# Two transformer layers on one core: PSUM banks written beside each step, with new step orders, in place of seven banks in strict turn

### What is the reference?

```python
x = L0_attn_x                                   # (16, 512, 128)
xn = _layernorm(x, axis=-1)
s = _L0_attn_ref(xn, Wq, Wkv, null_kv, Wout)    # 16 heads of 64, one shared key/value, a null key, causal
g = _silu(_L0_ffn_ref(xn, w_gate, w_up, w_down))# hidden 384, int weights times 1/127
x = x + s * g
xn = _layernorm(x, axis=-1)
s = _L1_attn_ref(xn, W_qkv, b_qkv, W_proj, b_proj)   # 16 heads of 8, causal
g = _silu(_L1_ffn_ref(xn, Win, bin_, W1, b1, W2, b2, Wout, bout))  # per-feature MLP 64 x 16, relu
x = x + s * g
```

### What does the change do?

The lists of steps carry a bank number after a colon (four digits for the four banks of a layer-1 step, two for `prep1`), `steps` parses them into a dictionary from step to banks, and `Flow` takes a step's bank from there and no longer counts round. Bank 7 stays with `den` and `out0`. The order of the steps within FIRST, BOTH and LAST is another too; the set of steps is the same. No instruction of a step is changed. The diff, with BOTH in full and FIRST and LAST cut:

```diff
@@ -79,53 +79,62 @@
 
 def steps(text):
 
-    return [tuple(int(x) if x.isdigit() else x for x in word.split(".")) for word in text.split()]
+    words = [word.partition(":") for word in text.split()]
+    return {tuple(int(x) if x.isdigit() else x for x in name.split(".")): tuple(int(x) for x in home) for name, _, home in words}
 
 
 FIRST = steps("""
-    ln.0 nx.0 xt.0 kv prep0.0 gate.0 vs up.0 gate.1 prep0.1 prep0.2 sm.0.0.0 sm.0.1.0 sm.0.0.1 sm.0.1.1 sm.0.0.2
-    sm.0.2.0 sm.0.2.1 sm.0.1.2 prep0.3 sm.0.2.2 sm.0.3.0 sm.0.3.1 sm.0.3.2 max.0.0 sm.0.4.0 sm.0.4.1 up.1 sm.0.5.0
...
+    ln.0 nx.0 xt.0:0 kv:1 prep0.0:2 vs:3 gate.0:4 prep0.1:5 prep0.2:6 sm.0.0.0:0 sm.0.1.0:1 sm.0.0.1:2 sm.0.0.2:3
+    sm.0.1.1:4 sm.0.2.0:5 sm.0.1.2:6 sm.0.2.1:0 sm.0.3.0:1 sm.0.3.1:2 prep0.3:3 sm.0.2.2:4 sm.0.3.2:5 max.0.0
...
 """)
 
 BOTH = steps("""
-    ln.0 nx.0 xt.0 lt kv prep0.0 rt vs norm.0 norm.1 norm.2 prep0.1 norm.3 norm.4 out0.0 gate.0 prep0.2 out0.1
-    sm.0.0.0 sm.0.1.0 norm.5 out0.2 up.0 sm.0.0.1 norm.6 sm.0.1.1 sm.0.0.2 out0.3 sm.0.1.2 out0.4 sm.0.2.0 norm.7
-    sm.0.2.1 gate.1 out0.5 sm.0.3.0 sm.0.2.2 up.1 sm.0.3.1 sm.0.3.2 out0.6 gate.2 max.0.0 up.2 out0.7 mt.0.0 sm.0.4.0
-    ln.1 prep0.3 sm.0.4.1 down st.0.0.0 st.0.1.0 nx.1 sm.0.5.0 sm.0.4.2 st.0.0.1 st.0.1.1 sm.0.5.1 sm.0.5.2 xt.1
-    st.0.0.2 st.0.1.2 sm.0.6.0 sm.0.7.0 prep0.4 prep1.0 st.0.2.0 st.0.3.0 sm.0.6.1 s1 st.0.2.1 st.0.3.1 sm.0.7.1
-    av0.0.0 sm.1.0.0 ex.0 av0.0.1 v1 ex.1 ex.2 sm.1.0.1 ex.3 st.0.2.2 st.0.3.2 prep0.5 con.0 sm.1.0.2 av0.1.0 sm.0.6.2
-    sm.0.7.2 max.1.0 av0.1.1 max.0.1 sm.0.8.0 mt.1.0 ex.4 sm.0.8.1 ex.5 mt.0.1 sm.0.8.2 sm.0.9.0 ex.6 ex.7 sm.0.9.1
-    sm.0.10.0 prep1.1 st.1.0.0 sm.0.11.0 den.0 st.1.0.1 sm.0.10.1 st.0.4.0 sm.0.9.2 sm.0.10.2 st.0.5.0 sm.0.11.1
-    st.0.4.1 sm.1.1.0 st.0.5.1 st.0.4.2 st.0.5.2 st.0.6.0 prep0.6 st.0.7.0 sm.0.11.2 max.0.2 st.1.0.2 con.1 sm.1.1.1
-    av0.2.0 av0.2.1 sm.1.1.2 prep1.2 max.1.1 mt.0.2 st.0.6.1 st.0.7.1 st.0.6.2 st.0.7.2 ffo av1.0.0 mt.1.1 sm.1.2.0
-    av1.0.1 av0.3.0 sm.1.2.1 av0.3.1 st.1.1.0 den.1 sm.0.12.0 st.1.1.1 sm.1.2.2 st.0.8.0 st.0.9.0 sm.0.13.0 st.0.8.1
-    st.0.9.1 max.1.2 st.1.1.2 sm.0.12.1 mt.1.2 sm.0.13.1 prep1.3 st.0.8.2 st.0.9.2 st.0.10.0 sm.0.12.2 av1.1.0
-    sm.1.3.0 av1.1.1 prep0.7 st.1.2.0 av0.4.0 sm.1.3.1 av0.4.1 st.0.11.0 st.1.2.1 sm.1.3.2 st.0.10.1 st.0.11.1
-    st.0.10.2 sm.0.13.2 sm.0.14.0 max.1.3 st.0.11.2 st.1.2.2 mt.1.3 sm.0.15.0 sm.0.14.1 sm.0.15.1 sm.0.14.2 sm.0.15.2
-    av1.2.0 max.0.3 av0.5.0 av1.2.1 mt.0.3 av0.5.1 st.1.3.0 den.2 st.1.3.1 st.1.3.2 st.0.12.0 st.0.13.0 st.0.12.1
-    st.0.13.1 st.0.12.2 av1.3.0 st.0.13.2 av1.3.1 st.0.14.0 tr.0 tr.1 tr.2 tr.3 st.0.15.0 st.0.14.1 st.0.15.1
-    st.0.14.2 att st.0.15.2 proj av0.6.0 av0.6.1 av0.7.0 av0.7.1 den.3 denc
+    ln.0 nx.0 xt.0:3 lt:0 kv:2 gate.0:5 rt:6 vs:4 prep0.0:1 prep0.1:3 norm.0:0 norm.1:2 norm.2:6 up.0:5 norm.3:4
+    gate.1:1 norm.4:3 out0.0 out0.1 norm.5:0 sm.0.0.0:2 prep0.2:6 sm.0.0.1:5 sm.0.1.0:4 out0.2 sm.0.0.2:1 norm.6:3
+    sm.0.1.1:0 sm.0.2.0:2 out0.3 sm.0.2.1:6 sm.0.1.2:5 norm.7:4 out0.4 sm.0.3.0:1 up.1:3 out0.5 sm.0.2.2:0 sm.0.3.1:2
+    sm.0.3.2:6 gate.2:5 max.0.0 up.2:4 out0.6 out0.7 mt.0.0:1 prep0.3:3 ln.1 sm.0.4.0:0 sm.0.5.0:2 nx.1 down:6
+    sm.0.4.1:5 st.0.0.0:4 st.0.1.0:1 st.0.0.1:3 st.0.1.1:0 sm.0.5.1:2 xt.1:4 st.0.0.2:1 st.0.1.2:3 sm.0.4.2:6
+    st.0.2.0:0 sm.0.5.2:5 sm.0.6.0:2 sm.0.6.1:1 prep1.0:34 sm.0.7.0:6 st.0.3.0:0 sm.0.6.2:5 st.0.2.1:2 s1:1 v1:3
+    st.0.3.1:0 st.0.2.2:4 prep0.4:2 sm.0.7.1:6 ex.0:5 sm.0.7.2:0 ex.1:4 ex.2:1 av0.0.0:3 sm.1.0.0:5246 max.0.1
+    st.0.3.2:0 ex.3:1 av0.0.1 sm.1.0.1:5021 av0.1.0:4 con.0:3 mt.0.1:6 av0.1.1 sm.1.0.2:5036 prep0.5:2 ex.4:1 max.1.0
+    ex.5:4 sm.0.8.0:5 sm.0.9.0:0 ex.6:3 sm.0.8.1:6 ex.7:1 prep1.1:24 mt.1.0:3 den.0 sm.0.8.2:5 st.0.4.0:1 st.0.5.0:0
+    con.1:6 sm.1.1.0:2314 st.0.4.1:0 st.0.5.1:5 st.0.4.2:6 st.0.5.2:0 sm.1.1.1:2536 st.0.6.0:0 st.0.7.0:1 st.0.6.1:4
+    st.0.7.1:0 sm.0.10.0:2 st.0.6.2:1 prep0.6:4 st.1.0.0:5013 av0.2.0:6 sm.1.1.2:2540 max.1.1 av0.2.1 st.1.0.1:1325
+    sm.0.9.1:4 sm.0.9.2:0 sm.0.11.0:6 sm.0.10.1:1 mt.1.1:3 st.0.7.2:2 st.1.0.2:4530 sm.0.11.1:2 sm.0.10.2:6 prep1.2:14
+    sm.0.11.2:5 max.0.2 av1.0.0:3 sm.0.12.0:2 av1.0.1 st.1.1.0:0614 av0.3.0:5 sm.1.2.0:3026 mt.0.2:1 av0.3.1
+    st.1.1.1:4130 sm.1.2.1:2564 den.1 st.1.1.2:1302 st.0.8.0:5 sm.0.13.0:6 sm.0.12.1:1 st.0.9.0:3 sm.1.2.2:4026
+    prep1.3:51 st.0.8.1:3 st.0.9.1:4 st.0.8.2:0 st.0.9.2:2 max.1.2 av1.1.0:6 sm.1.3.0:5341 mt.1.2:0 av1.1.1
+    st.0.10.0:2 st.0.11.0:0 sm.1.3.1:5364 st.0.10.1:2 st.0.11.1:1 st.0.10.2:0 prep0.7:2 st.1.2.0:5103 av0.4.0:6
+    sm.1.3.2:4512 av0.4.1 sm.0.13.1:0 max.1.3 st.1.2.1:3451 st.1.2.2:2603 sm.0.14.0:4 sm.0.15.0:5 mt.1.3:1 sm.0.14.1:2
+    st.0.11.2:6 sm.0.15.1:4 sm.0.12.2:0 sm.0.13.2:3 sm.0.14.2:1 sm.0.15.2:5 av1.2.0:6 max.0.3 av0.5.0:2 av1.2.1
+    mt.0.3:4 st.1.3.0:0315 av0.5.1 st.1.3.1:6403 den.2 st.1.3.2:1526 st.0.12.0:4 st.0.13.0:0 st.0.12.1:3 st.0.13.1:1
+    ffo:5 st.0.12.2:2 av1.3.0:6 st.0.13.2:4 av1.3.1 st.0.14.0:0 tr.0:3 tr.1:1 tr.2:5 st.0.15.0:2 tr.3:4 st.0.14.1:6
+    st.0.15.1:0 st.0.14.2:3 att:1 st.0.15.2:2 proj:5 av0.6.0:6 av0.6.1 av0.7.0:4 av0.7.1 den.3 denc
 """)
 
 LAST = steps("""
-    lt rt norm.0 norm.1 norm.2 norm.3 norm.4 out0.0 norm.5 out0.1 norm.6 out0.2 norm.7 out0.3 out0.4 out0.5 out0.6
-    out0.7 ln.1 nx.1 xt.1 prep1.0 v1 s1 sm.1.0.0 ex.0 ex.1 ex.2 ex.3 sm.1.0.1 con.0 ex.4 ex.5 ex.6 sm.1.0.2 max.1.0
-    ex.7 prep1.1 con.1 mt.1.0 sm.1.1.0 sm.1.1.1 st.1.0.0 sm.1.1.2 st.1.0.1 max.1.1 mt.1.1 st.1.0.2 prep1.2 av1.0.0
...
+    lt:1 rt:2 norm.0:5 norm.1:4 norm.2:3 norm.3:6 norm.4:0 out0.0 norm.5:1 out0.1 norm.6:2 out0.2 norm.7:5 out0.3
+    out0.4 out0.5 out0.6 out0.7 ln.1 nx.1 xt.1:4 prep1.0:36 v1:0 s1:1 sm.1.0.0:2543 ex.0:6 ex.1:0 ex.2:1 ex.3:2
+    sm.1.0.1:6504 con.0:1 ex.4:3 ex.5:2 sm.1.0.2:6510 ex.6:3 max.1.0 ex.7:4 prep1.1:62 con.1:5 mt.1.0:3 sm.1.1.0:1046
...
 """)
 
@@ -138,10 +147,11 @@
 
 def flow_order():
 
-    order = [(stp, 0) for stp in FIRST]
+    order = {(stp, 0): home for stp, home in FIRST.items()}
     for i in range(1, B):
-        order += [(stp, i - (stp in LATE)) for stp in BOTH]
-    return order + [(stp, B - 1) for stp in LAST]
+        order.update({(stp, i - (stp in LATE)): home for stp, home in BOTH.items()})
+    order.update({(stp, B - 1): home for stp, home in LAST.items()})
+    return order
 
 
 class Flow:
@@ -151,12 +161,12 @@
 
 
 
-    def __init__(self, order, banks, bank_filled, bank_drained):
-        self.order = order
+    def __init__(self, homes, banks, bank_filled, bank_drained):
+        self.order = list(homes)
         self.banks, self.bank_filled, self.bank_drained = banks, bank_filled, bank_drained
-        self.unit, uses, turn = {}, [0] * 8, 0
+        self.unit, uses = {}, [0] * 8
         self.lead, made = {}, [0, 0]
-        for stp, i in order:
+        for (stp, i), home in homes.items():
             kind, layer = stp[0], LEADS.get(stp[0], stp[1] if stp[0] == "xt" else None)
             if layer is not None:
                 made[layer] += 2 if kind == "prep1" else 1
@@ -171,11 +181,7 @@
                 names = [stp[:2]] if stp[2] == 0 else []
             else:
                 names = [] if kind in ("ln", "nx", "max", "denc") else [stp]
-            for name in names:
-                if kind in ("den", "out0"):
-                    b = SUMS
-                else:
-                    b, turn = turn, (turn + 1) % SUMS
+            for name, b in zip(names, (SUMS,) if kind in ("den", "out0") else home):
                 self.unit[name, i] = (b, uses[b])
                 uses[b] += 1
```

More of the change, by code:

```diff
@@ new lines @@
+    sm.0.1.1:4 sm.0.2.0:5 sm.0.1.2:6 sm.0.2.1:0 sm.0.3.0:1 sm.0.3.1:2 prep0.3:3 sm.0.2.2:4 sm.0.3.2:5 max.0.0
+    sm.0.4.0:6 sm.0.4.1:0 sm.0.5.0:1 sm.0.5.1:2 mt.0.0:3 sm.0.6.0:4 sm.0.4.2:5 up.0:3 sm.0.7.0:6 sm.0.6.1:0 sm.0.7.1:1
+    gate.1:2 sm.0.5.2:4 st.0.0.0:5 st.0.1.0:3 st.0.0.1:6 st.0.1.1:0 st.0.0.2:5 st.0.1.2:3 prep0.4:1 st.0.2.0:6
+    sm.0.6.2:0 st.0.3.0:2 st.0.2.1:5 st.0.3.1:4 st.0.2.2:3 st.0.3.2:6 prep0.5:1 sm.0.7.2:2 max.0.1 av0.0.0:0 av0.0.1
+    sm.0.8.0:5 mt.0.1:4 av0.1.0:3 sm.0.9.0:6 av0.1.1 sm.0.10.0:1 sm.0.11.0:2 sm.0.8.1:0 sm.0.9.1:4 den.0 st.0.4.0:5
@@ new lines @@
+    st.0.5.0:6 st.0.4.1:3 st.0.5.1:1 st.0.4.2:2 sm.0.8.2:0 st.0.5.2:4 sm.0.10.1:5 st.0.6.0:6 st.0.7.0:3 st.0.6.1:1
+    sm.0.11.1:2 st.0.7.1:0 st.0.6.2:4 sm.0.9.2:5 sm.0.10.2:6 prep0.6:3 sm.0.11.2:1 av0.2.0:0 max.0.2 st.0.7.2:2
+    av0.2.1 mt.0.2:4 av0.3.0:5 prep0.7:6 av0.3.1 sm.0.12.0:3 sm.0.12.1:1 den.1 st.0.8.0:2 st.0.9.0:0 st.0.8.1:4
+    st.0.9.1:6 st.0.8.2:5 st.0.9.2:3 sm.0.13.0:1 st.0.10.0:2 st.0.11.0:0 sm.0.12.2:4 sm.0.13.1:6 sm.0.14.0:5
+    sm.0.14.1:3 sm.0.13.2:1 st.0.10.1:2 sm.0.15.0:0 st.0.11.1:4 sm.0.15.1:6 st.0.10.2:2 sm.0.14.2:5 st.0.11.2:4
@@ L98 @@
+    sm.0.15.2:3 max.0.3 av0.4.0:2 av0.4.1 mt.0.3:1 av0.5.0:4 av0.5.1 up.1:0 den.2 st.0.12.0:6 st.0.13.0:5 st.0.12.1:3
```

(18 more changed lines are left out.)

### Where does the old version spend its time?

One profiled execution on the slowest core, in us unless ns is written; L12 is line 12 of the kernel. 1 busy time (PEld: TensorE's weight loads), 2 busy tenths in 40 slices (PEclk: granted clock), 3 DMA queues, 4 the chain that ended last, 5 costly groups with the idle time before them and its releaser, 6 DMA issues.

```text
span 2342.9 us, 45716 instructions
## 1 busy us (share of the span) xinstructions
PE 2149.2 (92%) x15408; PEld 1421.2 (61%) x15408; DVE 1719.6 (73%) x6303; ACT 1237.7 (53%) x2561; POOL 744.7 (32%) x940
## 2 busy tenths in 40 slices
PE   3999999999999999999999999999999999999977
PEld 2575665757557575665757556565655757566543
DVE  5578685876859688685977869588685967869554
ACT  1446466464655646466464655646465564645624
POOL 1533334232332323334232332423233233332400
PEclk9999999999999999999999999999999999999977
DMA  4221220312112021120312122031121212122000
GB/s 127 58 66 31 54 47 18 78 25 60 36 40 63 18 71 36 49 48 22 74 25 60 36 50 56 14 73 34 49 48 27 69 25 70 26 55 47 14 10 6
DMA packets 84057, 106.51 MB, mean 45 GB/s; under 512 B 12144, under 2 KB 42480, under 8 KB 83568
## 3 DMA queue, kind: packets, MB, share of 16 engines
q1 hardware_dynamic: 83824, 103.58, 18.1%
HBM read 13.36 MB, written 4.19 MB: 7 GB/s over the span
## 4 chain that ended last, share of the span: by engine, by line
PE 61%; DVE 17%; ACT 8%; issue 7%; SPq 3%; DMA 3%; POOL 1%; DVEq 0%; POOLq 0%; ACTq 0%
PE bank L1057 7%; PE bank L960 6%; PE bank L914 6%; PE bank L883 6%; DVE bank L687 6%; PE bank L915 5%; PE bank L1007 5%; PE bank L896 3%; PE bank L818 3%; PE bank L820 3%; PE bank L819 3%; DVE rowmax L687 2%; PE bank L929 2%; ACT probs L517 2%; PE bank L849 1%
## 5 line engine op out<-in xcount | busy, mean ns | idle before, releaser
L687 DVE CUSTOM_DVE_ANT_0 bank<-bank,res 128x128 f32<-128x128 f32 (+3 forms) x2048 | 944.2, 520 | 125.4 <-PE bank L883 80.2
L422 POOL TENSOR_SCALAR_AFFINE_SELECT probs<-probs 128x256 f32<-128x256 f32 x512 | 196.1, 409 | 935.1 <-ACT probs L505 935.1
L505 ACT ACTIVATE probs<-bank 128x384 f32<-128x384 f32 (+1 forms) x768 | 363.4, 546 | 66.9 <-PE bank L915 62.3
L517 ACT ACTIVATE probs<-bank 128x384 f32<-128x384 f32 (+1 forms) x768 | 335.7, 546 | 52.0 <-PE bank L929 48.7
L914 PE MATMUL bank<-q_two,k_lead 128*128 128x256 f32 (+2 forms) x1024 | 342.5, 350 | 8.0 <-DMA q_max<-max_t 6.5
L960 PE MATMUL bank<-probs,v 128*64 128x512 f32 (+3 forms) x2048 | 318.9, 443 | 0.0
L915 PE MATMUL bank<-q_max,k_rest 128*128 128x256 f32 (+2 forms) x1024 | 314.4, 323 | 0.0
L454 ACT ACTIVATE o<-bank 128x512 f32<-128x512 f32 x192 | 114.7, 597 | 341.4 <-PE bank L960 223.3
L687 DVE DVE_READ_ACCUMULATOR2_ANT rowmax<- 128x1 f32 x2048 | 285.3, 139 | 0.3
L883 PE MATMUL bank<-k_lead,q_two 128*128 128x256 f32 (+2 forms) x1024 | 274.8, 350 | 5.0 <-DMA q_max<-q_max 2.8
L435 POOL TENSOR_TENSOR key_sum<-key_sum,probs 128x512 f32<-128x512 f32 (+1 forms) x256 | 268.2, 1048 | 20.1
(11 more groups left out here) (149 smaller groups left out, 3257.9 us busy)
## 6 DMA issues: line engine op xcount, KB each, us to landing
q_two<-q_max SPq DMA_DIRECT2D x256, 128.0 KB, 2.3
q_two<-q_rest SPq DMA_DIRECT2D x256, 128.0 KB, 2.3
q_max<-q_max SPq DMA_DIRECT2D x128, 128.0 KB, 2.3
x_t<-x_dram SPq DMA_DIRECT2D x32, 256.0 KB, 3.0
q_max<-max_t SPq DMA_DIRECT2D x256, 4.0 KB
q_st<-max_t SPq DMA_DIRECT2D x256, 4.0 KB
out<-x_t SPq DMA_DIRECT2D x16, 256.0 KB, 2.3
probs<-stg_dram SPq DMA_DIRECT2D x1, 2048.0 KB, 9.7
```

Of the source, the lines that this page charges most:

```text
L422: last = nc.gpsimd.affine_select(pr[:, j], pr[:, j], [[0, 2], [1, P]], ALU.is_ge, 0.0, base=0, channel_multiplier=-1)
L505: nc.scalar.activation(probs[0][:, h % GH, a:b], ps[:, 0:b - a], ACT.Exp, scale=float(D0) ** -0.5).then_inc(drained(stp), 1)
L517: nc.scalar.activation(probs[1][:, j, a:b], ps[:, 0:b - a], ACT.Exp, scale=float(D1) ** -0.5).then_inc(drained(name), 1)
L687: last = v.tensor_tensor_reduce(ps[:, at:at + w], ps[:, at:at + w], R("maskq")[:, T - w:T], 1.0, -3e38, ALU.add, ALU.max, rowmax[layer][:, ...
```

### What were the times without the change?

| quantity | value |
|---|---|
| time, median of 3 runs (lowest to highest) | 2346.83 us (2346.68 to 2347.82) |
| profiled execution: time, span | 2344.65 us, 2342.9 us |
| TensorE busy (PE) | 2149.2 us, 92% |
| VectorE busy (DVE) | 1719.6 us, 73% |
| ScalarE busy (ACT) | 1237.7 us, 53% |
| GpSimd busy (POOL) | 744.7 us, 32% |
| mean granted TensorE clock | 0.968 of full speed |
| chain of waits, share of the span | PE 61%, DVE 17%, ACT 8%, issue 7%, SPq 3%, DMA 3% |

### What was expected?

TensorE was taken to bound the steady passes, busy 132.15 of 140 us. 15 passes x 1.9 us (1.3 bank waits, 0.6 others) = 28, plus perhaps 2 in the last pass: 2347 - 30 = 2317; predicted 2318 us, between 2290 and 2350.

### Did it help?

Change in run time: -0.29%.

The kernel after the change took 2338.77 us (median of 6 runs, 2335.59 to 2340.14), the kernel before 2346.76 us (6 runs). The ratio is 0.9971, with a 95% interval of 0.9958 to 0.9984: faster by 8 us where 29 were forecast. The time is inside the forecast range, and the sign is right; the size is not.

The account below looks back on a forecast made before the run.

Parts of the forecast that it names:

- the sign: Whole kernel: faster by over 0.2%, chance 0.70; within 0.2%, 0.10; slower by over 0.2%, 0.20.
- The bank term: TensorE's waits for rowmax, o and probs banks, 1.7 us a pass: named banks take away 1.3 us a pass.
- the premise that no engine's work changes: All engines, steady passes: the same steps run, only on other banks and in another order.
- the term for the data waits: TensorE's other idle time, 3 us or so a pass, xn and x_rest left aside: the new order wins 0.6 us a pass.
- The strongest rival: From a follow-up's forecast: mt too close behind max whatever GpSimd does, wait near 1.9 us a pass, about 2334 us; no chance given.
- The slower side: Steady passes: banks reused sooner, producers nearer users, 1.5 us of waits a pass net, about 2369 us; slower by over 0.2%, 0.20.

### Why was the prediction half right?

**The bank term nearly held, as idle time.** The forecast took 1.3 us a pass from TensorE's waits for PSUM banks that another engine had not yet drained. In three steady passes they fell from 5.1 to 1.9 us, 1.1 a pass. Both halves of the change are needed for that: banks written beside the old orders won 4 us (2341.5 us, ratio 0.9982), and the new orders with the banks in strict turn took 2475.0 us. The forecast also counted each microsecond of idle time taken from TensorE as one won, and that did not hold: with banks written beside the old orders idle time fell by 16 us, matmul time rose by 12.5, and the span fell by 3.5.

**The step that failed is the premise that no engine's work changes**, and with it the term for the data waits. The forecast put any lost time of VectorE at nothing, and took 0.6 us a pass off TensorE's waits for data, on no better ground than that the new order can shorten some. With the same instructions VectorE was busy 24.0 us longer over the run (1719.6 to 1743.6 us), and those waits for data (the ones at the head of a pass left aside, as the forecast did) grew by 1.4 us a pass in the same three passes. Some went (for the queries and keys of layer 1, for a reciprocal, for the rows of maxima), but two grew by more: the wait for max_parts, the row maxima as VectorE hands them over, from 7.5 to 32.2 us over the run, and the wait of the scores for the query transfers from 2.8 to 15.4. Idle time of TensorE ended at 196.1 us, where it had been 193.7. The 8 us that were measured came as shorter matmul time, 2149.2 to 2139.9 us; the runs don't say why, so that the sign came out right is in part luck.

**The main cause is a collision that the prediction never looked for**: the new order puts more of VectorE's max step, four small operations that finish the row maxima, beside the key sums, with which GpSimd adds up probabilities. In one such step a maximum over 16 elements took 1.28 us instead of 0.17 and ended with the key sum, and the cast behind it took 1.25 us and ended with the next. Over the run the maximum went from 328 to 478 ns in the mean and the subtraction behind it (p_arg) from 186 to 373, together 21.6 of the 24.0 us that VectorE lost. The step `mt`, in which TensorE turns the maxima into rows for the queries, waits for this chain.

The Trainium skill has this, in "SBUF — State Buffer", section "Who interferes with whom": a VectorE instruction with two SBUF inputs contends with a GpSimd instruction that reads SBUF, and the order of issue decides which of the two blocks. The trace agrees for the maximum, which started behind the key sum: 1.28 us against 0.17.

**How far that is shown.** With one max step moved in front of four score reductions, so that it is done before the key sum begins, and nothing else touched, the kernel took 2305.6 us, ratio 0.9840 to the kernel before (0.9825 to 0.9856): the change alone has 0.9971. The max step was back at 0.17 us an operation, VectorE's busy time fell by 32.1 us, the kernel's by about 31, and no other wait took the place of the one that went. Part of that collision, at the cast, stood in the old order too (40.7 us over the run before, 41.2 after, 24.9 with the step moved), so the 31 us are its price and not the price of the change. With the key sums cut short (the denominators left out) VectorE's busy time fell by 84.7 us in the new orders and by 61.0 in the old ones, and the kernels' by 96 and 75. From these three pairs a microsecond that VectorE lost cost 0.97 to 1.23 us, so the 24.0 us that the change added cost some 23 to 30 us, an estimate; the measured time missed the forecast of 2318 us by 21. With the sums cut short VectorE was busy equally long in both (1658.9 and 1658.6 us), and the gap between the orders was 28 us in place of 8, about what was forecast for the change. That the two figures meet does not prove the forecast's sum, as its terms did not come out one by one.

**The strongest rival fell.** It said that `mt` simply stands too close behind the max step in the new order. With `mt` moved behind a step of matmuls the wait for max_parts all but went (32.2 to 4.6 us over the run), but the time stayed at 2337.0 us and VectorE's busy time at 1743.0: the loss came back as waits for banks, 9.1 us for rowmax at the layer-1 scores, which VectorE drains, and 11.6 us for probs at the transposed scores, which ScalarE drains. VectorE's lost time is what counted, not the place where TensorE waited for it.

**The slower side** that the prediction named was banks reused sooner and producers moved closer to their users, at 1.5 us of waits a pass net. Waits for banks fell instead, and waits for data grew, but for the collision more than for the distance; net, TensorE's idle time rose by 0.3 us a pass (105.3 to 109.5 us in 14 passes).

**Left open**: why matmul time fell by 9.3 us with the change, by 9.6 more with the one step moved, and rose by 12.5 with written banks on the old order; how much of the 96 and 75 us is VectorE's, as the granted clock was higher in those two profiles (0.975 and 0.973 against 0.966 and 0.968); and the wait for the query transfers, which stayed in every run of the new orders (2.1 us or more in the three passes).

### What carries over to other kernels?

When an order of work is changed, look at what each moved step will run beside, on engines that share no data with it: here the same instruction took seven times as long. An engine with idle time is not thereby free: VectorE was busy 73% of the span, and what it lost came back about one for one. A row's mean hides the collision; the minimum, median and maximum of a line's duration, and the timeline of its longest cases, show it (174, 176 and 1216 ns for p_arg, whose mean is 373). And a wait that is covered by moving the waiting step only moves, as long as the engine it waits for is late; move the late engine's step instead.

### What did the runs show of the hardware?

The key sums cost far more than their place off the critical path suggests: with them cut to 8 columns the kernel before ran 75 us faster, though TensorE's wait for key_sum itself was 6.3 us in all. VectorE's operations with two inputs in SBUF stretched: 512 elements took 1453 and 1589 ns in the mean beside the sums and 692 without, 16 elements 373 to 478 against 173 to 175. So did a cast with one input, 16 elements in 322 ns against 168. The score reductions, which read a PSUM bank and one tile in SBUF, kept their time beside a running key sum: in the kernel with one max step moved, 0.73 us for 512 elements both at 1003.80, before the sum that starts at 1004.77, and at 1005.10, inside it.
